# The fill of a rotary cross-attention stage, rebuilt: tables, small loads, inverse roots, banks and the order of the transfers

## What was changed

- The two tables of the queries (which held the factor 0.125) are gone; queries and keys share one cosine table, loaded for one chunk of 128 features only, and one sine table. The factor 0.125 is applied in the exponential.
- Three bias columns come as one load of contiguous runs, and the key mask is laid out in runs too.
- The inverse roots of the row norms of sequences 0 to 3 are computed on VectorE in a shorter form (`quick_roots`); GpSimd keeps those from sequence 4 on.
- In the fill, the sum of the two turned products is taken by VectorE instead of GpSimd, and the fill of `V` with ones by GpSimd instead of VectorE.
- Four products of the fill go to the PSUM banks of the transposed scores and of the outputs, which are idle there.
- The value products of sequences 0 to 2 move behind the first scores; loads, spreads and stacks are issued in another order, and the output weights behind the stack of queries 2.

```diff
+def quick_tiles(sb):
+
+    return {"less": sb("less", [P, NU]), "some": sb("bent", [P, NU]), "r": [sb(f"qr{i}", [P, NU]) for i in range(2)]}
+
+
+def quick_roots(nc, dve, t, q, moments, quick_step, n):
+
+
+    base = QUICK_STEPS * n
+
+    def after(i, ins):
+
+        ins.then_inc(quick_step, 1)
+        dve.wait_ge(quick_step, base + i)
+
+    dve.wait_ge(moments, 2 * n + 2)
+    after(1, nc.vector.tensor_scalar(t["ve"][:, :], t["mv"][:, :, 1], EPS, None, ALU.add))
+    nc.vector.tensor_scalar(q["less"][:, :], t["ve"][:, :], -0.5, None, ALU.mult)
+    after(2, nc.vector.tensor_scalar(t["guess"][:, :], t["ve"][:, :].bitcast(I32), -0.5, HALF_ROOT, ALU.mult, ALU.add))
+    r, i = t["guess"][:, :].bitcast(F32), 2
+    for k, out in enumerate((q["r"][0], q["r"][1], t["r"][2])):
+        for u in range(NU):
+            ins = nc.vector.scalar_tensor_tensor(q["some"][:, u:u + 1], r[:, u:u + 1], q["less"][:, u:u + 1], r[:, u:u + 1],
+                                                 ALU.mult, ALU.mult)
+        after(i + 1, ins)
+        after(i + 2, nc.vector.scalar_tensor_tensor(out[:, :], q["some"][:, :], 1.5, r, ALU.add, ALU.mult))
+        r, i = out[:, :], i + 2
...
 XS_ROOM = 4
-
-
-FILL = ("k", 0), ("v", 0), ("x", 0), ("q", 0), ("k", 1), ("v", 1), ("x", 1), ("q", 1), ("k", 2), ("v", 2)
-LAST_FILL = {2: (("x", 2),), 5: (("q", 2),), 9: (("m", 0),), 12: (("x", 3),)}
+SCALE = 0.125
+
+
+READY = 3
+FILL = ("k", 0), ("x", 0), ("k", 2)
+FILL_ALONE = ("q", 0), ("x", 1), ("k", 1), ("q", 1)
+LAST_FILL = {2: (("x", 2),), 5: (("q", 2),), 9: (("m", 0),), 10: (("v", 0),), 12: (("x", 3),), 13: (("v", 1),), 15: (("v", 2),)}
 
 
 def rotary_tasks(b, h):
...
     order = list(FILL) + [t for b in range(-1, B) for h in range(H) for t in rotary_tasks(b, h)] + list(DRAIN_TASKS)
-    return {task: (i % 2, i // 2) for i, task in enumerate(order)}
+    table = {task: (i % 2, i // 2) for i, task in enumerate(order)}
+    table.update({task: (2 + i, 0) for i, task in enumerate(FILL_ALONE)})
+    return table
 
 
...
     w = {"wq": by_chunk(part("W2", 1, 0)), "wk": by_chunk(part("W2", 1, 1)), "wv": by_chunk(part("W2", 1, 2)), "wo": sb("wo", [P, NC, D])}
-    w.update({k: sb(k, [P, NC]) for k in ("bq", "bk", "bv")})
+    columns = sb("columns", [P, 3 * NC])
+    w.update({k: columns[:, i * NC:(i + 1) * NC] for i, k in enumerate(("bq", "bk", "bv"))})
     w["bo"] = sb("bo", [P, D])
     stacks = lambda a: a.rearrange("p (e h t) -> p e h t", e=3, h=H)
-    return {"w": w, "w_in": w_in, "keys": keys, "key_off": key_off, "tables_in": tables, "ctx_in": ctx_in, "stack_rows": stack_rows,
+    return {"w": w, "columns": columns, "w_in": w_in, "keys": keys, "key_off": key_off, "tables_in": tables, "ctx_in": ctx_in, "stack_rows": stack_rows,
...
-            "tables": {k: by_chunk(part("W1", 1, i)) for i, k in enumerate(tables)},
+            "cos": part("W1", 1, 0)[:, 0:SEQ], "sin": by_chunk(part("W1", 1, 1)),
             "fq": part("W2", 1, 3), "fk": part("W1", 2, 0), "rq": part("W1", 2, 1), "rk": part("W1", 2, 2), "tq": part("W1", 2, 3),
...
     sp.dma_start(mem["C"][n], mem["ctx_in"][n].rearrange("(c p) t -> p c t", p=P)).then_inc(mem["c_in"][n], 16)
 
 
+def load_matrix(sp, mem, k, done):
+
+    sp.dma_start(mem["w"][k][:, :, :], mem["w_in"][k].rearrange("(c p) n -> p c n", p=P)).then_inc(done, 16)
+
+
 def load_rotary(sp, mem):
 
-    w, w_in = mem["w"], mem["w_in"]
-
-    def matrix(k, done):
-        sp.dma_start(w[k][:, :, :], w_in[k].rearrange("(c p) n -> p c n", p=P)).then_inc(done, 16)
-
-    def columns(k, done):
-        sp.dma_start(w[k][:, :], w_in[k].rearrange("(c p) -> p c", p=P), allow_slow_non_contiguous=True).then_inc(done, 16)
-
-    def table(k, done):
-        sp.dma_start(mem["tables"][k][:, :, :], mem["tables_in"][k].rearrange("(c p) t -> p c t", p=P)).then_inc(done, 16)
-
     load_context_of(sp, mem, 0)
-    matrix("wk", mem["k_in"])
-    columns("bk", mem["k_in"])
-    table("cosk", mem["k_in"])
-    table("sink", mem["k_in"])
-    matrix("wv", mem["v_in"])
-    columns("bv", mem["v_in"])
-    sp.dma_start(mem["mcu"][:, :], mem["keys"].rearrange("b (u p) -> p (b u)", p=P), allow_slow_non_contiguous=True).then_inc(mem["v_in"], 16)
-    matrix("wq", mem["q_in"])
-    columns("bq", mem["q_in"])
-    table("cosq", mem["q_in"])
-    table("sinq", mem["q_in"])
+    load_matrix(sp, mem, "wk", mem["k_in"])
+    sp.dma_start(mem["columns"][:, :], mem["w_in"]["columns"]).then_inc(mem["k_in"], 16)
+    sp.dma_start(mem["cos"], mem["tables_in"]["cos"]).then_inc(mem["k_in"], 16)
+    sp.dma_start(mem["sin"][:, :, :], mem["tables_in"]["sin"].rearrange("(c p) t -> p c t", p=P)).then_inc(mem["k_in"], 16)
+
+
+def load_more(sp, mem):
+
+    load_matrix(sp, mem, "wq", mem["q_in"])
     load_context_of(sp, mem, 1)
-    load_context_of(sp, mem, 2)
     for k, rows in (("KS", mem["stack_rows"][0:3, :]), ("QS", mem["stack_rows"][1:4, :])):
         sp.dma_start(mem[k + "_rows"], rows).then_inc(mem["rows_in"], 16)
 
 
+def load_values(sp, mem):
+
+    load_matrix(sp, mem, "wv", mem["v_in"])
+    sp.dma_start(mem["mcu"][:, :], mem["keys"]).then_inc(mem["v_in"], 16)
+
+
 def load_rest(sp, mem):
 
     w, w_in = mem["w"], mem["w_in"]
-    for n in range(3, B):
-        load_context_of(sp, mem, n)
     sp.dma_start(w["wo"][:, :, :], w_in["wo"].rearrange("(c p) n -> p c n", p=P)).then_inc(mem["o_in"], 16)
     sp.dma_start(w["bo"][:, :], w_in["bo"].partition_broadcast(P)).then_inc(mem["o_in"], 16)
 
 
 def rotary_and_experts(nc, tag, c, mem, X, Y, L, gate, x_dram, gate_f, ids_dram, rows_dram, out, w1_in, w2_in, b1_in, b2_in, wg_in, bg_in):
 
-    M, w, tables = B, mem["w"], mem["tables"]
+    M, w = B, mem["w"]
     C, QS, KS, PT, V = mem["C"], mem["QS"], mem["KS"], mem["PT"], mem["V"]
...
         bankS, bankT, bankO = [bank("S0"), bank("S1")], [bank("T0"), bank("T1")], [bank("O0"), bank("O1")]
-        shared = [bank("A"), bank("B")]
...
 
-        bank_full, bank_taken = several("bank_full", 2), several("bank_taken", 2)
...
 
             load_sums(0)
             load_rotary(sp, mem)
-            for n in range(1, B):
-                load_sums(n)
-            for m in range(2):
-                spread_parts(m, 1)
-                stack(m, 1)
-                spread_parts(m, 0)
-                stack(m, 0)
-            sp.dma_start(mem["wg"][:, :, :], wg_in.rearrange("(c p) e -> p c e", p=P)).then_inc(mem["r_in"], 16)
-            sp.dma_start(mem["bg"][:, :], bg_in.partition_broadcast(P)).then_inc(mem["r_in"], 16)
+            load_sums(1)
+            load_more(sp, mem)
+            spread_parts(0, 1)
+            spread_parts(0, 0)
+            load_context_of(sp, mem, 2)
+            load_sums(2)
+            stack(0, 1)
+            stack(0, 0)
+            load_values(sp, mem)
+            spread_parts(1, 1)
+            stack(1, 1)
+            spread_parts(1, 0)
+            stack(1, 0)
+            load_sums(3)
             spread_parts(2, 1)
             stack(2, 1)
-            load_rest(sp, mem)
+            load_sums(4)
+            load_context_of(sp, mem, 3)
             max_to_queries(0)
             spread_parts(2, 0)
             stack(2, 0)
+            load_rest(sp, mem)
+            for n in range(5, B):
+                load_sums(n)
+            for n in range(4, B):
+                load_context_of(sp, mem, n)
+            sp.dma_start(mem["wg"][:, :, :], wg_in.rearrange("(c p) e -> p c e", p=P)).then_inc(mem["r_in"], 16)
+            sp.dma_start(mem["bg"][:, :], bg_in.partition_broadcast(P)).then_inc(mem["r_in"], 16)
             for b in range(0, M):
...
 
             def queries(m):
                 if m == 0:
-                    pe.wait_ge(mem["q_in"], 16 * 4)
+                    pe.wait_ge(mem["q_in"], 16)
...
                 ins.then_inc(y_ready, 1)
 
             keys(0)
-            project_values(0)
             turn_rows(0)
             queries(0)
+            turn_rows(1)
             keys(1)
-            project_values(1)
-            turn_rows(1)
             queries(1)
             keys(2)
-            project_values(2)
             for h in range(H // 2):
                 scores(0, h)
             for h in range(H):
@@ -1373,8 +1417,14 @@
                     queries(2)
                 if h == 9:
                     turn_max(0)
+                if h == 10:
+                    project_values(0)
                 if h == 12:
                     turn_rows(3)
+                if h == 13:
+                    project_values(1)
+                if h == 15:
+                    project_values(2)
             early = lambda n: 0 <= n < EARLY_ONES - 1
             for b in range(0, M):
...
                 act.wait_ge(pv_done, QUADS * m + h // 4 + 1)
-                nc.scalar.activation(PT[h % 8], bankT[h % 2][:, :], ACT.Exp).then_inc(exp_done, 1)
...
 
             act.sem_inc(exp_done, 2)
             act.sem_inc(ot_out, 2)
-            for k in range(2):
+            for k in range(2 + len(FILL_ALONE)):
```

(124 more changed lines are left out.)

## The computation

```python
def _larope(t, seq_len):
    inv_freq = 1.0 / BASE ** (jnp.arange(0, D, 2, dtype=jnp.float32) / D)
    pos = GAMMA * (jnp.arange(L, dtype=jnp.float32) / float(seq_len))
    ang = pos[:, None] * inv_freq
    te, to = (t[..., 0::2], t[..., 1::2])
    re = te * cos - to * sin
    ro = te * sin + to * cos
...
q = x @ Wq + bq                                  # 16 heads of 16 features
k, v = jnp.split(context @ Wkv + bkv, 2, axis=-1)
q = _larope(q, Lq); k = _larope(k, Lk)
scores = jnp.einsum('bhqd,bhkd->bhqk', q, k) * SCALE      # SCALE = 0.125
scores = jnp.where(context_mask[:, None, None, :], scores, -jnp.inf)
out = jnp.einsum('bhqk,bhkd->bhqd', softmax(scores), v)
return out @ Wo + bo
...
x = x + tanh(g_xattn[0]) * L0_xattn(layernorm(x), context, ...)
x = x + tanh(g_ffn[0]) * L0_ffn(layernorm(x), ...)
x = x + tanh(g_xattn[1]) * L1_xattn(layernorm(x), context, ...)
x = x + tanh(g_ffn[1]) * L1_ffn(layernorm(x), ...)
```

## Where the time went without the edit

| | before |
|---|---|
| time, median of 3 executions | 1350.16 us (1348.41 to 1352.78) |
| profiled execution: its own time, its span | 1353.81 us, 1352.0 us |
| busy share of the span: PE, PEld, DVE, ACT, POOL | 87%, 70%, 58%, 46%, 41% |
| PE busy in 860-870, 870-880, 880-890, 890-900 us | 0.00, 0.00, 6.42, 4.64 us |
| PE busy in 900-910, 910-920, 920-930, 930-940, 940-950 us | 3.08, 9.11, 6.66, 5.72, 5.75 us |
| DVE busy in the same five | 2.22, 3.92, 8.94, 7.39, 6.07 us |
| granted clock in the same five, as a share of full speed | 0.67, 0.68, 0.66, 0.67, 0.50 |

### Profiler output for the unedited kernel

How to read it: one execution, slowest core, us unless ns; L and a number is a source line. 1 busy time by engine, 2 the same in 40 slices (tenths; PEclk the granted TensorE clock), 3 DMA queues, 4 the chain that set the end, 5 groups by cost and what they waited for, 6 DMA issues and landing times. The chain is left out here.

```text
span 1352.0 us, 27251 instructions
## 1 busy us (share of the span) xinstructions
PE 1181.2 (87%) x8333; PEld 944.7 (70%) x8333; DVE 786.6 (58%) x2994; ACT 624.9 (46%) x1515; POOL 554.8 (41%) x927
## 2 busy tenths in 40 slices
PE   4599999999997999899999999346988868689996
PEld 3366667676654888789999999333656645689995
DVE  4588878888873488855333333226868866532231
ACT  2268777888885332233333333011555535233331
POOL 3334454545433344545333333145454433433431
PEclk9799999999997999999999999776899989899998
DMA  4766674545411971132222222287434785511110
GB/s 107 176 128 169 144 171 101 116 98 117 97 36 22 378 197 33 48 45 36 37 41 35 37 40 31 40 180 176 100 84 114 152 248 188 188 34 48 39 36 6
DMA packets 116790, 137.64 MB, mean 102 GB/s; under 512 B 25739, under 2 KB 103065, under 8 KB 111740
## 3 DMA queue, kind: packets, MB, share of 16 engines
q1 hardware_dynamic: 101416, 106.73, 33.3%
q0 software_dynamic: 15232, 29.17, 9.6%
HBM read 102.51 MB, written 35.97 MB: 102 GB/s over the span
## 5 line engine op out<-in xcount | busy, mean ns | idle before, releaser
L765 DVE CUSTOM_DVE_ANT_0 att_masked_scores<-att_S,Bm 128x256 bf16<-128x256 f32 x512 | 190.2, 419 | 38.2 <-PE att_S L507 26.7
L640 ACT ACTIVATE att_PT<-att_T 128x512 f32<-128x512 f32 x256 | 146.3, 591 | 50.1 <-PE att_T L529 46.2
L2401 ACT ACTIVATE moe_hT<-moe_H,moe_b 128x128 f32<-128x128 f32 x312 | 89.2, 369 | 170.2 <-PE moe_H L2314 168.9
L2326 PE MATMUL moe_Z<-moe_W,moe_hT 128*128 x624 | 141.6, 380 | 0.8 <-DVE moe_z L2626 0.8
L2489 POOL DMA_INDIRECT x<-Y,X x39 | 62.5, 1602 | 156.3 <-DVE Y L2637 152.0
L2326 PEld LDWEIGHTS moe_Z<-moe_W,moe_hT 128*128 128x128 f32 x624 | 115.5, 190 | 15.5 <-issue 1.2
L507 PE MATMUL att_S<-L_KS,L_QS 96*128 96x256 bf16 x512 | 99.2, 276 | 21.3 <-DMA L_KS<-att_k_dram 14.7
L1774 DVE TENSOR_REDUCE out_mx<-out_S 128x2 f32<-128x512 f32 x128 | 85.2, 685 | 28.6 <-PE out_S L1210 27.9
L529 PE MATMUL att_T<-L_QS,L_KS 99*128 99x256 bf16 x512 | 97.9, 273 | 4.0 <-ACT att_T L645 3.7
L2314 PEld LDWEIGHTS moe_H<-moe_aT,ff_w 128*128 128x128 f32 x832 | 96.8, 192 | 4.0 <-issue 2.1
L2314 PE MATMUL moe_H<-moe_aT,ff_w 128*128 128x128 f32 x832 | 97.2, 275 | 2.3 <-DVE X L2621 1.7
(11 more groups left out here) (451 smaller groups left out, 2550.3 us busy)
## 6 DMA issues: line engine op xcount, KB each, us to landing
moe_W<-in_L_ffn_W SPq DMA_DIRECT2D x16, 1024.0 KB, 13.0
L_W<-in_L_ffn_W POOLq DMA_DIRECT2D x12, 1024.0 KB, 11.5
att_q_dram<-att_pq SPq DMA_DIRECT2D x16, 384.0 KB, 4.0
att_k_dram<-att_pk SPq DMA_DIRECT2D x16, 384.0 KB, 2.8
L_QS<-att_q_dram SPq DMA_DIRECT2D x16, 384.0 KB, 4.7
L_KS<-att_k_dram SPq DMA_DIRECT2D x16, 384.0 KB, 8.1
L_QS<-att_q_dram SPq DMA_DIRECT2D x16, 256.0 KB, 5.6
L_KS<-att_k_dram SPq DMA_DIRECT2D x16, 256.0 KB, 8.6
```

The costliest lines, as they stand in the source:

```text
L640: nc.scalar.activation(PT[:, h % 8, :], bankT[h % 2][:, :], ACT.Exp).then_inc(exp_done, 1)
L765: ins = nc.vector.tensor_tensor_reduce(masked_scores[:, h % 2, u, :], bankS[h % 2][:, u * SEQ:(u + 1) * SEQ], masks[m // B][0][:, u * SEQ: ...
L2326: ins = nc.tensor.matmul(bankZ[:, 0:D], eT[:, s % 2, f * P:(f + 1) * P], w2e[:, f, :], start=(f == 0), stop=(f == NF - 1))
L2401: ins = nc.scalar.activation(eT[:, s % 2, g * P:(g + 1) * P], bankH[half][:, f * P:(f + 1) * P], ACT.Relu, bias=b1[:, bass.ds(e * NF + g, 1)])
```

## Measured

The edit hardly moved the run time (-0.42%).

| | before | after |
|---|---|---|
| time, median | 1350.24 us (20 runs) | 1344.28 us (20 runs) |
| ratio to before, 95% interval | | 0.9958 (0.9946 to 0.9969) |
| profiled execution, its span | 1353.81 us, 1352.0 us | 1344.11 us, 1342.4 us |
| block of layer 1 begins (first load) | 873.95 us | 871.70 us |
| first scores, from the block's start | 45.3 us | 36.5 us |

The kernel is 6.0 us faster, 0.42%; forecast were 13. The last four lines are differences of starts in the two traces. They are of one execution each, and the profiled execution before was 3.6 us above its median, so they overstate the gain somewhat.

The account below looks back on a forecast made before the run. No engine is full in the rotary fill; a chain of small steps and transfers sets the time. 11 us off the first scores, 29 us becoming about 26, makes 14, less 1 behind: 1337 us, 8 in 10 between 1328 and 1346.

Parts of the forecast that it names:

- First scores 11 us earlier: Rotary fill: reordered spreads and stacks land key parts in 3 to 4 us, second stacks near 908; scores start 11 us earlier.
- The stretch between first and transposed scores from 29 to 26 us: VectorE paces it: 16 us for maxima, the rest queries, two norms' moments, one set of roots and small copies.
- The waits for GpSimd go: Between first and transposed scores, VectorE no longer waits for GpSimd, but takes on the sums; part of 29 us becoming about 26.
- Behind the fill, all that was gained less 1 us: The untouched pipeline behind moves forward whole by the 14 us gained, less 1 us for waits on the output weights.
- The other side: SyncE's in-order waits for sequence 2 make the bias product or third stack hold TensorE: 1356 us; chance of slower 0.03.

## Review

### Why the forecast came out too large

The forecast was 1337 us, 13 us less than before: 11 us off the start of the first scores, 3 us off the stretch from there to the first transposed scores, 1 us lost behind. The measured time is 1344.28 us, 6.0 us less. That is inside the range of 1328 to 1346 us, near its slow end, and less than half of the gain that was forecast.

**What set the outcome.** Three value products of TensorE, moved in between the first scores, took back about half of what the change was to gain. With them back ahead of the scores, and their weights loaded earlier, the kernel took 1338.45 us (ratio to the kernel before 0.9913, 0.9892 to 0.9935, against 0.9958, 0.9946 to 0.9969, for the change): 5.8 us less, and close to the forecast. The gain that was left needs the new order in which SyncE issues the loads. With the old order of the loads in the changed kernel it took 1352.9 us, 8.6 us more than the change (1.0012, 0.9998 to 1.0026): VectorE then waited 11.16 us for the rows of sequence 1, 0.65 us in the change, since these stood behind value and query weights and two contexts. The order does not give the gain alone: issuing the rows of sequences 2 to 7 later in the kernel before was worth only about 3 us (0.9981, 0.9964 to 0.9998).

**First scores 11 us earlier: right in kind, 8.8 us in size.** From the block's start they moved from 45.3 to 36.5 us. The wait for the rows of sequence 1 fell from 7.65 to 0.65 us, and that for its roots, 7.48 us, went. Up to the last stack the forecast held: the key parts were to be written out 19 us after the block's start, and were at 19.4; the query stack was to be issued at 27 us, and was from 26.4 to 27.4. Its landing was mis-sized: 7 us were forecast, and the last piece of 128 KB took 9.06 us. In the 4.5 us ahead of it SyncE had issued a context and a set of rows (512 KB) and the key stack (768 KB), and the DMA engines were busy all the while (a share of 1.02 from 899.10 to 908.16 us). Which of these transfers cost it, no run separates. The value weights issued behind it did not: in two runs with these loaded earlier the piece took 9.14 and 9.33 us. The Trainium skill says in "DMA: Bandwidth & Descriptors", section "Queues, rings and completion order", that each DMA engine takes the descriptors of an issuer's ring in order. The traces agree: in the kernel before, key parts that were issued behind seven row loads were read back 7.9 us later, and 2.8 us later with six of the seven moved behind the stacks. The Trainium skill also advises, in "DMA: Bandwidth & Descriptors", section "Rules for kernel authors", to issue a load early and wait for it late. Here the measurement decides: loads issued early but needed late stood ahead of the rows of sequence 1, which were needed at once, and the old order cost 8.6 us. Early is right only relative to what else is in line.

**The stretch between first and transposed scores from 29 to 26 us: this is the step that failed.** It was summed from VectorE's work alone, 24 maxima and small things. It grew to 33.9 us. The change puts three value products of TensorE into this stretch, and the forecast named the move but gave it no price. There are two score banks, so VectorE has work for 1.4 us (two maxima of 0.70) when TensorE turns to something else. The value products stood in the chain of waits with 3.41, 2.60 and 1.73 us, and VectorE waited 11.4 us for scores in seven waits, against 1.8 us in two before the change. The granted clock decided what each cost. The first ran at 0.50 of full speed (the level of 1.2 GHz); in the 3.97 us before it TensorE had been busy for 1.43. The second ran at 0.69 on average, and the third at 1.00 (2.4 GHz), at the end of 6.3 us in which TensorE did not pause. With the value products ahead of the scores the stretch took 26.1 us; with the products cut to almost nothing in place, 28.5 us. Before the change they had stood ahead of the first scores, where TensorE waited for transfers; the change moved them onto the path. That 26.1 us is the forecast figure is in part luck: VectorE was busy for 21.2 us of it and idle for the rest, where the forecast had it busy throughout.

**The waits for GpSimd go: true, and worth little there.** With the roots of sequence 3 put back on GpSimd the transposed scores started 1.9 us later, and the kernel took 1345.14 us, within the spread of the change. That run has a wait of its own (the roots stood behind ScalarE's copy of a value product), so it does not price the roots, neither on GpSimd nor the 3.0 us that they take of VectorE's chain in the change.

**Behind the fill, all that was gained less 1 us: not one to one.** In the change the first transposed scores moved by 3.9 us and the median time by 6.0. In the kernel with the products ahead they moved by 13.0 us and the time by 11.7, which is what the forecast said. Against the change, the transposed scores started 7.3 us earlier with the products cut short and the time fell by 2.6; they started 1.0 us earlier with the weights alone early and it fell by 3.0. In the traces the change gained 3.9 us at the first transposed scores and 6.0 us where the maxima of sequence 1 go back into the query stack (from 91.6 to 85.6 us of the block), which is also the gain of the medians. Between the two the clock averaged 1.00 of full speed after and 0.94 before (each up to 1000 us); that it gave the 2 us is not shown. Farther on single traces scatter: the gain stood at 7.4 us ahead of a late wait for the query stack of sequence 7, at 10.3 behind it (it took 19.4 us before, 16.6 after), and at 7.5 at the end of the block.

**The other side,** SyncE's waits holding back the output weights or the third stack until the time is lost, did not happen: the weights were issued at 937.70 us, and the bias product ran at 947.00 us without a wait for them.

**What stays open.** Loading the value weights early with the products left between the scores gave 1341.27 us (ratio 0.9936, 0.9914 to 0.9957). Its transposed scores start nearly as late as in the change (69.4 us against 70.4), and of the 4.1 us by which its block is shorter in the trace, 1.2 are there ahead of the wait for the last query stack. Its interval overlaps that of the change and that of the kernel with the products ahead. So it is shown that the products delay the transposed scores by 7 to 9 us, and that the whole move with its weights costs 5.8 us at the end; whether 3 or 6 us of these belong to the products alone is not settled. Open too is how the gain that remains is shared between roots, tables, sums and banks. With the old order of the loads all of these together gained nothing, and the later rows alone, without them, gave 3 us of 6.

### What to carry to other kernels

When work is moved out of one stage, price it where it lands, on its own engine and at the clock granted there: a stretch in which two engines hand over a double buffer has no room for a third job longer than one hand-over. Fill the waits for transfers with it instead, if a bank is idle then. And in an in-order issue queue, put every transfer behind all that are needed sooner: rows that VectorE needed at once landed 11.9 us after their issue behind value weights, query weights and two contexts of 256 KB each, and 4.6 us after it with these issued behind them. The kernel with its loads in that old order took 8.6 us more.

### What the runs showed of the hardware that was not expected

The last piece of a stack, 128 KB, took 8.93 to 9.87 us to land in the five kernels that issue a context, a set of rows and the key stack in the few us ahead of it, whether the value weights stood ahead of the stacks or behind; it took 5.52 us where the loads had long landed and the key stack was issued 7.4 us ahead of the query stack. One wait at a late stack, read in one execution each of eight kernels, gave 15.6 to 19.4 us. This spread of 3.8 us is more than half of what the whole change gained: a gain below 0.3% can't be read from one trace of each kernel.
